# Four graph layers on one core: the last head's sums and the combination moved at a graph's end, and the last graph's ramps, masks and store

### What does this kernel compute?

```python
def _L3_gnn_ref(h, adj_mask, W, a):
    Wh = (h @ W).reshape(b, n, H, HD).transpose(0, 2, 1, 3)
    e1 = jnp.einsum('bhnd,d->bhn', Wh, a1)
    e2 = jnp.einsum('bhnd,d->bhn', Wh, a2)
    e = e1[:, :, :, None] + e2[:, :, None, :]
    e = jnp.where(adj_mask[:, None, :, :] == 0, -jnp.inf, e)
    e = jnp.where(e >= 0, e, ALPHA * e)
    attn = jax.nn.softmax(e, axis=-1)
    h_prime = jnp.einsum('bhij,bhjd->bhid', attn, Wh)
    return h_prime.transpose(0, 2, 1, 3).reshape(b, n, D_OUT)
...
h = jnp.maximum(_layernorm(x, axis=-1), 0.0)
x = x + _L3_gnn_ref(h, adj, L3_gnn_W, L3_gnn_a)
```

### What was edited?

- TensorE forms the product of the whole mask for the last tile of rows in head 6, behind that of head 6, and none in head 7. VectorE copies the last group out after mask 3 of head 7.
- `combine3` works on heads 0 to 6 first (subtract, multiply by `beta`), then adds up the last head, then adds the positive part of heads 0 to 6, runs `node_ends`, and does the same three steps for head 7.
- In the last graph tile 7 of every head has no ramp: VectorE compares the scores in PSUM with `neg_last` and multiplies by the mask in one instruction.
- In the last graph VectorE does the division and the residual for the first half of the tiles, GpSimd for the second, and each half is stored for itself.

```diff
+        def ramped(b):
+            return T if b + 1 < B else T - 1
...
-            store_out(B - 1)
-            sp.wait_ge(stored, ZERO_ROWS + B * 16)
+            for half, ready, count in ((slice(0, HALF), last_half_ready, 2), (slice(HALF, T), x4_ready, B)):
+                sp.wait_ge(ready, count)
+                sp.sem_inc(requests_begun, 1)
+                sp.dma_start(out_d[B - 1][:, half, :], xres[:, half, :]).then_inc(stored, 16)
+            sp.wait_ge(stored, ZERO_ROWS + (B + 1) * 16)
...
-                n = all_out[:, :, :, 0:HD]
+                tiles = slice(0 if b + 1 < B else HALF, T)
+                n = all_out[:, tiles, :, 0:HD]
...
-                        ramps(b, 1, head, range(0 if head > 1 else 3, T))
+                        ramps(b, 1, head, range(0 if head > 1 else 3, ramped(b)))
...
-                            values_of_all(head)
+                            if head < HEADS - 1:
+                                values_of_all(head)
+                            if head == HEADS - 2:
+                                values_of_all(HEADS - 1)
...
+                elif ramped(b) < T:
+                    dve.tensor_scalar(neg_last[:, :], ends[:, T - 1, H:2 * H], -1.0, None, ALU.mult)\
+                        .then_inc(v_att, ch.one())
...
             def positive(b, head, j):
-                dve.wait_ge(ramp_ready, b * RAMPS + T - COMPARED + head * T + j + 1)
                 here = pos[:, head % 2, j, :]
-                dve.tensor_tensor(here, here, mask_t[:, j, :], ALU.min).then_inc(pos_ready, 1)
+                dve.wait_ge(ramp_ready, b * RAMPS + T - COMPARED + head * ramped(b) + min(j + 1, ramped(b)))
+                if j >= ramped(b):
+                    if head >= 2:
+                        dve.wait_ge(head_done, b * HEADS + head - 1)
+                    dve.wait_ge(src_spread, b * (1 + HEADS) + head + 2)
+                    dve.scalar_tensor_tensor(out=here, in0=wide_e[head % 2], scalar=neg_last[:, head:head + 1],
+                                             in1=mask_t[:, j, :], op0=ALU.is_gt, op1=ALU.mult)\
+                        .then_inc(pos_ready, 1)
+                else:
+                    dve.tensor_tensor(here, here, mask_t[:, j, :], ALU.min).then_inc(pos_ready, 1)
...
+            def scaled_minus(b, hs):
+                W = HD + 1
+                dve.wait_ge(head_ready, b * HEADS + hs.stop)
+                dve.wait_ge(all_ready, b * 3 + 3)
+                minus = head_out[:, hs, :, W:2 * W].rearrange("p h t w -> p t h w")
+                a = all_out[:, :, hs, :]
+                dve.tensor_tensor(a, a, minus, ALU.subtract).then_inc(v_att, ch.one())
+                dve.wait_ge(v_att, ch.value)
+                factor = beta[:, :, hs].unsqueeze(3).broadcast_to([P, T, hs.stop - hs.start, W])
+                dve.tensor_tensor(a, a, factor, ALU.mult).then_inc(v_att, ch.one())
+
+            def add_plus(b, hs):
+                plus = head_out[:, hs, :, 0:HD + 1].rearrange("p h t w -> p t h w")
+                a = all_out[:, :, hs, :]
+                dve.wait_ge(v_att, ch.value)
+                dve.tensor_tensor(a, a, plus, ALU.add).then_inc(v_att, ch.one())
+
+            def combine3(b, has_next):
+                most, last = slice(0, HEADS - 1), slice(HEADS - 1, HEADS)
+                a = all_out[:, :, :, :]
+                scaled_minus(b, most)
+                sum_head(b, HEADS - 1)
+                add_plus(b, most)
                 if has_next:
                     node_ends(b + 1, 0)
-                dve.wait_ge(v_att, ch.value)
-                dve.tensor_tensor(a, a, plus, ALU.add).then_inc(v_att, ch.one())
+                scaled_minus(b, last)
+                add_plus(b, last)
                 dve.wait_ge(v_att, ch.value)
                 dve.reciprocal(recip[:, :, :], a[:, :, :, HD]).then_inc(combined_ready, 1)
+                if not has_next:
+                    res = xres[:, 0:HALF, :].rearrange("p t (h f) -> p t h f", h=HEADS)
+                    n = all_out[:, 0:HALF, :, 0:HD]
+                    dve.wait_ge(combined_ready, B)
+                    dve.tensor_tensor(n, n, recip[:, 0:HALF, :].unsqueeze(3).broadcast_to([P, HALF, HEADS, HD]),
+                                      ALU.mult).then_inc(last_half_ready, 1)
+                    dve.wait_ge(last_half_ready, 1)
+                    dve.tensor_tensor(res, n, res, ALU.add).then_inc(last_half_ready, 1)
...
+                        if head == HEADS - 1 and j == SUM_AFTER + 1:
+                            keep_all(b, 2)
...
-                keep_all(b, 2)
-                sum_head(b, HEADS - 1)
                 combine3(b, has_next)
```

More of the change, by code:

```diff
@@ L157, in graph_layers_kernel @@
         neg_dst = sb("neg_dst", [P, T])
+        neg_last = sb("neg_last", [P, HEADS])
         beta = sb("beta", [P, T, HEADS])
@@ L295, in graph_layers_kernel @@
         x4_ready = sem("x4_ready")
+        last_half_ready = sem("last_half_ready")
         combined_ready = sem("combined_ready")
@@ L447, in finish @@
                 pool.sem_inc(gathers_begun, 1)
-                res = xres[:, :, :].rearrange("p t (h f) -> p t h f", h=HEADS)
-                n = all_out[:, :, :, 0:HD]
-                pool.tensor_tensor(n, n, recip[:, :, :].unsqueeze(3).broadcast_to([P, T, HEADS, HD]), ALU.mult)\
+                tiles = slice(0 if b + 1 < B else HALF, T)
+                count = tiles.stop - tiles.start
+                res = xres[:, tiles, :].rearrange("p t (h f) -> p t h f", h=HEADS)
+                n = all_out[:, tiles, :, 0:HD]
+                pool.tensor_tensor(n, n, recip[:, tiles, :].unsqueeze(3).broadcast_to([P, count, HEADS, HD]), ALU.mult)\
                     .then_inc(divided, 1)
@@ L733, in attention @@
                 split(b, 1, 0, 1)
-                ramps(b, 1, 0, range(3, T))
+                ramps(b, 1, 0, range(3, ramped(b)))
                 split(b, 1, 1, 0)
@@ L1522, in sum_head @@
                                   AX.X, ALU.add).then_inc(head_ready, 1)
-            def combine3(b, has_next):
+            def scaled_minus(b, hs):
                 W = HD + 1
-                dve.wait_ge(head_ready, b * HEADS + HEADS)
+                dve.wait_ge(head_ready, b * HEADS + hs.stop)
                 dve.wait_ge(all_ready, b * 3 + 3)
-                plus = head_out[:, :, :, 0:W].rearrange("p h t w -> p t h w")
-                minus = head_out[:, :, :, W:2 * W].rearrange("p h t w -> p t h w")
-                a = all_out[:, :, :, :]
+                minus = head_out[:, hs, :, W:2 * W].rearrange("p h t w -> p t h w")
+                a = all_out[:, :, hs, :]
@@ L1531, in combine3 @@
                 dve.tensor_tensor(a, a, minus, ALU.subtract).then_inc(v_att, ch.one())
                 dve.wait_ge(v_att, ch.value)
-                dve.tensor_tensor(a, a, beta[:, :, :].unsqueeze(3).broadcast_to([P, T, HEADS, W]), ALU.mult).then_inc(v_att, ch.one())
+                factor = beta[:, :, hs].unsqueeze(3).broadcast_to([P, T, hs.stop - hs.start, W])
[5 more added lines that the diff above has]
+                dve.tensor_tensor(a, a, plus, ALU.add).then_inc(v_att, ch.one())
```

### What does the profiler show before the change?

The page is one execution under the profiler, slowest core; times in us unless marked ns, Lnnn a source line. Parts: engine busy times, 40 slices in busy tenths (PEclk is TensorE's granted clock), DMA queues, the critical chain, the costliest instruction groups (busy, mean ns, idle before and its releaser), DMA issues.

```text
span 1738.5 us, 35533 instructions
## 1 busy us (share of the span) xinstructions
PE 1450.2 (83%) x13765; PEld 1056.9 (61%) x13805; DVE 1384.5 (80%) x4118; ACT 1201.9 (69%) x1619; POOL 977.1 (56%) x922
## 2 busy tenths in 40 slices
PE   4976887988798987988788896988879897989975
PEld 2434665775566765775566764766657764766654
DVE  7855878998798878988798987988788865983486
ACT  6303478956698487965698577974698566974595
POOL 3777675675756576655755667665756757100000
PEclk9988998989998998989989898989989899989988
DMA  6442443232611334132611325123511224000000
GB/s 223 122 52 49 104 94 67 41 96 50 125 37 39 97 68 101 41 87 51 126 36 41 102 46 123 34 65 77 101 47 36 53 50 51 13 13 1 1 1 13
DMA packets 72619, 111.83 MB, mean 64 GB/s; under 512 B 16084, under 2 KB 50007, under 8 KB 72407
## 3 DMA queue, kind: packets, MB, share of 16 engines
q0 software_dynamic: 28416, 58.25, 19.2%
q1 hardware_dynamic: 43990, 50.95, 9.0%
HBM read 100.75 MB, written 8.39 MB: 63 GB/s over the span
## 4 chain that ended last, share of the span: by engine, by line
PE 43%; DVE 30%; ACT 19%; issue 6%; DMA 0%; POOLq 0%; ACTq 0%; POOL 0%; DVEq 0%; another core or an unknown queue 0%
ACT pos L631 7%; PE ps_a L1091 6%; DVE pos L1442 5%; PE ps_m L1052 5%; PE ps_e L1025 4%; ACT vp_sb L617 4%; PE ps_e L901 4%; DVE best_in L1218 3%; PE ps_a L981 3%; PE ps_m L1079 3%; PE ps_a L1044 3%; DVE gathered L1321 3%; ACT h L558 3%; DVE v_sb L1520 2%; DVE vp_sb L1435 2%
## 5 line engine op out<-in xcount | busy, mean ns | idle before, releaser
L456 POOL DMA_INDIRECT gathered<-feature_table,idx x792 | 849.2, 1072 | 420.5 <-issue 241.6
L631 ACT ACTIVATE pos<-ps_e,big_dst 128x1024 bf16<-128x1024 f32 x552 | 565.7, 1208 | 28.5 <-DVE pos L1450 15.2
L1442 DVE TENSOR_TENSOR pos<-pos,mask_t 128x1024 bf16<-128x1024 bf16 x512 | 325.7, 686 | 10.1 <-ACT pos L631 9.8
L1091 PEld LDWEIGHTS ps_a<-vp_sb,pos 128*128 128x128 bf16 x4096 | 212.4, 104 | 32.1 <-DVE pos L1442 18.5
L1091 PE MATMUL ps_a<-vp_sb,pos 128*128 128x102 bf16 x4096 | 227.4, 219 | 0.0
L450 POOL TENSOR_TENSOR all_out<-all_out,recip 128x1024 f32<-128x1024 f32 x8 | 15.5, 1934 | 306.7 <-DVE recip L1539 306.7
L1025 PE MATMUL ps_e<-v_sb 128*128 128x512 f32 x256 | 132.1, 597 | 11.3 <-ACT v_sb L689 9.6
L901 PE MATMUL ps_e<-h_t,src_bc 128*128 128x512 f32 x288 | 139.7, 607 | 0.0
L1488 DVE CUSTOM_DVE_ANT_0 pos<-ps_e,pos 128x1024 f32<-128x1024 f32 x64 | 78.1, 1220 | 76.4 <-ACT pos L700 74.1
L1052 PE MATMUL ps_m<-pos 128*128 128x128 f32 x1024 | 128.2, 279 | 8.5 <-DVE xres L1503 8.5
L1079 PE MATMUL ps_m<-vp_sb,mask_t 128*128 128x136 bf16 x1536 | 114.7, 232 | 18.0 <-DVE vp_sb L1435 18.0
(11 more groups left out here) (222 smaller groups left out, 2641.4 us busy)
## 6 DMA issues: line engine op xcount, KB each, us to landing
adj_sb<-in_adj SPq DMA_DIRECT2D x30, 1024.0 KB, 14.3
gathered<-feature_table,idx POOLq DMA_INDIRECT x792
xin<-in_x SPq DMA_DIRECT2D x8, 512.0 KB, 8.6
x<-in_x SPq DMA_DIRECT2D x8, 512.0 KB, 4.0
feature_table<-h SPq DMA_DIRECT2D x8, 512.0 KB, 5.8
out_x<-xres SPq DMA_DIRECT2D x8, 512.0 KB
pos<-in_adj SPq DMA_DIRECT2D x2, 1024.0 KB, 11.3
over_rows<-feature_table,over_idx POOLq DMA_INDIRECT x96, 5.3
```

What stands on the lines that cost most here:

```text
L456: pool.indirect_dma_start(out=out, out_offset=None, in_=tables[parity], in_offset=bass.IndirectOffsetOnAxis(ap=index, axis=0)).then_inc(do ...
L631: act.activation(pos[:, head % 2, j, :], wide_e[head % 2 if g else 1], ACT.Relu, bias=big_dst[:, j, head:head + 1], scale=STEEP).then_inc( ...
L1091: last = pe.matmul(tiles_a[:, t, 0:6 * W], pos[:, head % 2, j, rows(t)], vp[1][:, j, head, :, :].rearrange("p k w -> p (k w)"), start=Fals ...
L1442: dve.tensor_tensor(here, here, mask_t[:, j, :], ALU.min).then_inc(pos_ready, 1)
```

### What were the times without the change?

| what | before |
|---|---|
| time, median of 3 | 1741.23 us |
| time of the profiled execution | 1740.27 us |
| its span | 1738.5 us |
| PE busy (TensorE matmul) | 1450.2 us, 83% |
| DVE busy (VectorE) | 1384.5 us, 80% |
| ACT busy (ScalarE) | 1201.9 us, 69% |
| POOL busy (GpSimd) | 977.1 us, 56% |
| L631, ACT, the ramps | 552 of 1208 ns mean |
| L1442, DVE, the masks | 512 of 686 ns mean |
| L1079, PE, products of the whole mask | 1536 matmuls |
| L450, POOL, first step of the finish | 8 of 1934 ns mean |
| L1539, DVE, reciprocal at a graph's end | 8 of 553 ns |

### What was predicted before the run?

PE and DVE handing work to each other bound the seven ends; ScalarE, then a serial tail, the last graph. Ends +12 us and last graph -10 us sum to +2 us: 1743 us, between 1736 and 1750.

### What happened to the run time?

Slower: a run takes 0.53% more time than it did.

The kernel after the change takes 1748.76 us (median of five runs, 1746.47 to 1751.11) against 1739.53 us before in the same sets of runs: ratio 1.0053, 95% interval 1.0035 to 1.0070. It is slower by 0.5%. The profiled execution took 1747.41 us, its span is 1745.7 us (1738.5 us before).

What follows compares the result with a forecast made beforehand.

Steps and rivals of the forecast that it cites:

- The product of head 7 moved into head 6 delays head 6's sum by about 1.6 us and gives little back: Ordinary ends: the moved product (1.57 us) makes head 6's sum about 1.6 us later; little of that comes back.
- that VectorE then sets the end: Head 7 at ordinary ends: PE loses 1.57 us of work, but DVE then sets its end, so little comes back.
- The two steps of seven heads hold up the last sum and the projection by about 2.2 us: Ordinary ends: two DVE steps, about 1.13 us each, precede the last sum; it and the projection start about 2.2 us later.
- Each end loses 1.7 us, seven of them 12: Ordinary ends: later start of the projection less what comes back behind the node ends, +1.7 us each, +12 us for seven.
- 0.5 together: Behind the node ends: four small steps (estimated 1.3 us) replace 1.29 + 0.55 us, giving 0.5 us back per end.
- The last graph gains 10 us: Last graph: one 1.01 us ramp fewer per head and a shorter tail, together -10 us.
- the tail from the last mask: Last graph, last mask to the end: falls from 17.6 to about 12 us.
- what the fewer ramps save less VectorE's lag: Last graph: heads other than 0 save 7 us, less about 2.5 us for DVE's lag and head 6's later sum.
- Within 0.3% as the likeliest, 1743 us: Whole kernel: no difference that stands out, 1743 us; chance of within 0.3% was 0.58.
- The way to a slower end that was named: DVE can't follow at 7 us a head; last graph gives only 6 us, each end passes on 2.2 us: about 1751 us.

### Why was the prediction right in direction and range, and which steps were off?

**The outcome and its cause.** The kernel got 0.5% slower, 1748.76 us against 1739.53, because every ordinary end of a graph passes a delay to the next graph: in the profiled execution the seven ends lose 12.8 us and the stretches ahead of them and between them 4.2 us, together 17.0 us, against 9.8 us that the last graph gains. With the seven ordinary ends put back and the last graph left as changed, the kernel took 1730.89 us, 0.9942 of the time before; so the loss is in the ends and the gain in the last graph. At an end the next graph's projection on TensorE waits for two things, VectorE's last sum and ScalarE's turned features, and the change makes both 1.8 to 1.9 us late.

**The product of head 7 moved into head 6 delays head 6's sum by about 1.6 us and gives little back.** The delay is right: VectorE waits 2.88 us for that sum instead of 1.31, and the sum comes 1.5 to 1.6 us later at all seven ends. That little comes back holds for the projection, but not for the reason given, that VectorE then sets the end. With the products left in head 6 and the old order of the combination put back, VectorE's last sum was only 0.3 us late, so most of the 1.6 us came back there; the projection still began 1.8 us late, because it waited for ScalarE's features.

**The two steps of seven heads hold up the last sum and the projection by about 2.2 us.** The last sum comes 1.9 us later and the projection 1.8 us. The two instructions take 1.15 us each (1.13 forecast). With the new order alone they come 2.1 and 2.0 us later. But the step failed in what it left out: it let the projection wait for VectorE's last sum alone and had no term for ScalarE's turned features, the second gate. In the kernel before, the projection already began behind the turned features, which ended 0.04 us after the last sum. With the old order put back and the products left in head 6, the kernel took 1748.18 us. The later sum of head 6 also pushes back the masks of head 7, behind them stands the norm's shift on VectorE, and ScalarE's norm, the transposes and the turned features follow; the projection began 1.8 us late although the last sum was early. With the products put back and the new order left it took 1749.21 us: the features lay ready, and TensorE idled 2.76 us for the sum. Each half of the change costs the whole loss, and together they cost it once. With the products in head 6, the time fell only when both gates were opened (old order, and the shift ahead of the last three masks): to 1733.89 us.

**Each end loses 1.7 us, seven of them 12.** This is the mis-sized term. The profiled execution has 17.0 us up to the last graph, made of three parts:
- An end whose projection runs at the full clock loses only 1.2 us: the shorter steps and VectorE's earlier readiness give back 0.6 us, 0.3 each and not 0.5 together, from a delay of 1.8 and not 2.2 us. Seven such ends (1.17 us in the mean of the four) would lose 8.2 us.
- At three of the seven ends the projection runs at half the clock, and they lose 2.6 to 2.8 us. That brings the ends to 12.8 us. The forecast had no term for the clock, so that its 12 us lie near this sum is luck.
- The other 4.2 us come between the ends, 0.4 of them ahead of the first one. The same part is 3.7 us with the old order put back and 4.0 us with the products put back, but 1.5 us with both gates opened and -0.3 us with the ends as before. In the stretch behind the first end the delay grows from 1.60 to 2.66 us, and the granted clock is 0.80 where the kernel before had 0.85. No run took this part by itself, and delays of 1 to 2 us come and go there even with the ends of before, so its cause stays open.

The projection in the kernel after at two ends, with the five matmuls behind it: the stretch and its length, the busy time of PE, PEld, DVE, ACT and POOL, then the granted clock, the DMA share and GB/s:

```profile
1154.20:1156.30 2.10, 2.09 (x21) 2.09 (x22) 0.99 (x2) 0.00 (x0) 0.00 (x0) 1.00 0.00 0
1355.10:1358.80 3.70, 3.66 (x21) 3.67 (x22) 1.05 (x2) 0.00 (x0) 0.00 (x0) 0.56 0.00 0
```

The same matmuls, at 2.4 GHz in the first row and mostly at 1.2 GHz in the second, take 2.09 and 3.66 us. Ahead of both, TensorE had idled 1.28 us for the normed features, done 0.66 us of transposes and idled again 0.81 us. In the kernel before it had the masks' products in that time, and all seven projections ran in 2.02 us. The Trainium skill, page "TensorE: Matmul & The Clock Gate", section "What's actually happening", says that the clock gate goes by how busy the array has been recently, has a half and a full rate, and can fall differently from one run of a kernel to the next. The trace agrees in that the rate fell at one end and not at another behind the same idle times and work, 0.56 against 1.00, here within one run.

**The last graph gains 10 us.** Right in sum and parts. It gains 9.8 us: the ramps stay at 1.01 us with one fewer per head, VectorE waits 1.68 us for head 6's sum and finishes its masks 3.7 us behind the last ramp (0.7 before), and the tail from the last mask falls from 17.6 to 12.4 us (12 forecast). The rest of the gain, 4.6 us, is what the fewer ramps save less VectorE's lag (4.5 forecast).

**Within 0.3% as the likeliest, 1743 us.** This did not come: the kernel is 0.5% slower, which had a chance of 0.26. The direction of the sum was right, its size too small: 16.97 - 9.83 = 7.14 us in the profiled execution, and 9.2 us between the medians, against the 2 us of the sum. The ends lost 5 us more than the 12 forecast. Ends at the full clock would have lost 3.8 us less; the half clock at three projections added 4.6 us, and the 4.2 us between the ends, whose cause is open, came on top. The way to a slower end that was named has VectorE unable to follow in the last graph, which then gains 6 us, and 2.2 us lost at each end. Its 1751 us lie nearer to the measured time than 1743, but by luck: the last graph gained 9.8 us, and the loss has other parts.

### What carries over to other kernels?

Before moving work on an engine to fill a wait, list everything the next stage waits for and how late each would be: the chain names only the last to arrive, and here a second one had arrived 0.08 us before it. Undoing one half of such a change can leave the whole loss when both halves feed the same wait; undo each half alone, and both. Work that ran in the shadow of another engine's stage was free there, and costs nearly its full time once it is moved ahead of what starts that stage: with the new order alone, two steps of 1.15 us each made the projection 2.0 us late.

### What did the runs show of the hardware that was not expected?

A gap of TensorE can cost more than its own length. The projection ran wholly or mostly at half clock at three or four of seven ends in each of the three kernels that held it up, and at none in the three that did not: 2.94 (once 2.82) instead of 1.58 us for twelve matmuls.

Sharing the finish between VectorE and GpSimd saved about half of what halving the work suggests. Timeline of the kernel after, at its end:

```profile
1739.04 0.69 DVE L1587 TENSOR_TENSOR all_out<-all_out,recip 128x512 f32<-128x512 f32 x1
1739.18 1.46 POOL L462 TENSOR_TENSOR all_out<-all_out,recip 128x512 f32<-128x512 f32 x1 [175.96 <-DVE recip L1582]
1739.76 1.43 DVE L1590 TENSOR_TENSOR xres<-all_out,xres 128x512 f32<-128x512 f32 x1
1740.72 1.50 POOL L465 TENSOR_TENSOR xres<-all_out,xres 128x512 f32<-128x512 f32 x1
```

Before, GpSimd alone took 1.93 us for the first step of all tiles and 2.16 us for the second, 4.17 us from start to end. Shared, the four steps take 3.18 us from the first start to the last end; half of 4.17, about 2.1 us, is the estimate for halved work. GpSimd's half of the first step takes 1.46 us beside VectorE, and VectorE's add takes 1.43 us, twice its multiplication of the same size. The ends interlock: VectorE's add ends 0.55 us after GpSimd's first step. The Trainium skill, page "SBUF — State Buffer", section "Summary: rules for kernel authors", says that a VectorE operation with two SBUF inputs and a GpSimd operation that reads SBUF block each other, the second until the first is done; these four rows agree with that, though no run took the two apart.
